# A vision block on one core: order, PSUM banks and token halves of the last three steps

## The edit

Up to step 14 nothing changes. The last steps get four alterations, and two branches of the last image work by token halves.

- VectorE takes the statistics of y directly behind the sum y in steps 15 and 16 (images 13 and 14), where they stood behind the last cap, a turn of values and a maximum. In step 17 the sum and statistics of image 15 stand before the sum z of image 14.
- TensorE projects image 15 in step 17 before the sign product of image 14 rather than behind it, into banks 2 and 1 (one for each token half), and no longer waits for an earlier z.
- The transposes of y of images 13, 14 and 15 go to bank 0 and wait for the last upper maxima, not for the values' bank.
- For image 15 the sum y with its first statistics, the sum z and the store are made one token half at a time, with semaphores of their own for the first half; the sign product's halves go to banks 7 and 1.

No filler products are added to TensorE's program. The semaphores' declarations are left out.

```diff
@@ -177,6 +178,9 @@
         ps_z = bank[:, 7, :].rearrange("p (t d) -> p t d", t=T)
         ps_y = bank[:, 7, :].rearrange("p (t d) -> p t d", t=T)
         ps_qk = [bank[:, 7 - i, :].rearrange("p (t s) -> p t s", t=T) for i in range(2)]
+        ps_y_last = (bank[:, 2, 0:D], bank[:, 1, 0:D])
+        ps_z_last = (bank[:, 7, 0:D], bank[:, 1, 0:D])
+        ps_yt_last = bank[:, 0, :].rearrange("p (c s) -> p c s", c=T)
         ps_w = bank[:, 7, :].rearrange("p (c o) -> p c o", c=T)
 
 
...
@@ -334,6 +342,11 @@
                                      ).then_inc(st_in[n % ST_RING][hf], 16)
 
             def store_z(n):
+                if n == IMAGES - 1:
+                    for t in range(T):
+                        sp.wait_ge(z_done if t else top_z_done, n + 1 if t else 1)
+                        sp.dma_start(out[n, t * P:(t + 1) * P, :], z[:, n % 2, t, :]).then_inc(z_out[n % 2], 16)
+                    return
                 need(sp, z_done, n + 1)
                 sp.dma_start(out[n:n + 1].rearrange("a (t p) d -> p (a t) d", p=P),
                              z[:, n % 2, :, :]).then_inc(z_out[n % 2], 16)
@@ -413,8 +426,8 @@
                         store_z(i - 3)
                     if live(i + 4):
                         load_rows(i + 4)
-            for s in range(2):
-                sp.wait_ge(z_out[s], 16 * IMAGES // 2)
+            sp.wait_ge(z_out[0], 16 * IMAGES // 2)
+            sp.wait_ge(z_out[1], 16 * (IMAGES // 2 + 1))
 
 
         @block.gpsimd
@@ -642,7 +655,7 @@
             def copy_yt(n):
                 act.wait_ge(yt_done, n + 1)
                 need(act, ffn_done, n)
-                nc.scalar.copy(yn_t[:, :, :], ps_yt).then_inc(yt_copied, 1)
+                nc.scalar.copy(yn_t[:, :, :], ps_yt_last if n >= IMAGES - 3 else ps_yt).then_inc(yt_copied, 1)
 
             act.wait_ge(warmed, 1)
             nc.scalar.activation(first[:, :], first[:, :], ACT.Copy)
@@ -801,6 +814,15 @@
                                     attn[:, c, :, :, :].rearrange("p q x d -> p (q x d)")).then_inc(at_done, 1)
 
             def add_y(n):
+                if n == IMAGES - 1:
+                    dve.wait_ge(yn_done, T * (n - 1))
+                    for t in range(T):
+                        dve.wait_ge(proj_done if t else top_proj_done, n + 1 if t else 1)
+                        nc.vector.tensor_tensor(y[:, n % 2, t, :], ps_y_last[t], h_ring[:, n % H_RING, t, :],
+                                                ALU.add).then_inc(y_done if t else top_y_done, 1)
+                        dve.wait_ge(y_done if t else top_y_done, n + 1 if t else 1)
+                        nc.vector.bn_stats(stats2[:, t, :], y[:, n % 2, t, :]).then_inc(stats2_done, 1)
+                    return
                 dve.wait_ge(proj_done, n + 1)
                 need(dve, yn_done, T * (n - 1))
                 nc.vector.tensor_tensor(y[:, n % 2, :, :], ps_y, h_ring[:, n % H_RING, :, :],
@@ -808,7 +830,7 @@
 
             def measure_y(n):
                 dve.wait_ge(y_done, n + 1)
-                for t in range(T):
+                for t in range(T if n < IMAGES - 1 else 0):
                     nc.vector.bn_stats(stats2[:, t, :], y[:, n % 2, t, :]).then_inc(stats2_done, 1)
                 need(dve, shift2_done, n)
                 for t in range(T):
@@ -816,8 +838,14 @@
                     nc.vector.bn_aggr(mv2[:, t, :], stats2[:, t, :]).then_inc(mv2_done, 1)
 
             def add_z(n):
+                need(dve, z_out[n % 2], 16 * (n // 2))
+                if n == IMAGES - 1:
+                    for t in range(T):
+                        dve.wait_ge(ffn_done if t else top_ffn_done, n + 1 if t else 1)
+                        nc.vector.tensor_tensor(z[:, n % 2, t, :], ps_z_last[t], y[:, n % 2, t, :],
+                                                ALU.add).then_inc(z_done if t else top_z_done, 1)
+                    return
                 dve.wait_ge(ffn_done, n + 1)
-                need(dve, z_out[n % 2], 16 * (n // 2))
                 nc.vector.tensor_tensor(z[:, n % 2, :, :], ps_z, y[:, n % 2, :, :], ALU.add).then_inc(z_done, 1)
 
             nc.vector.memset(first[:, :], 0.0).then_inc(warmed, 1)
@@ -862,6 +890,9 @@
                 if i == 1:
                     copy_signs()
 
+                if i == LAST - 1:
+                    add_y(i - 2)
+                    measure_y(i - 2)
                 if live(i - 3):
                     add_z(i - 3)
                 if live(i - 1):
@@ -875,15 +906,17 @@
                 if live(i):
                     max_lo(i, 2)
 
-                if live(i - 2):
+                if live(i - 2) and i < LAST - 1:
                     add_y(i - 2)
+                    if i >= LAST - 3:
+                        measure_y(i - 2)
                 if live(i - 1):
                     cap(i - 1, 3)
                 if live(i - 1):
                     turn_values(i - 1, 2)
                 if live(i):
                     max_hi(i, 3)
-                if live(i - 2):
+                if live(i - 2) and i < LAST - 3:
                     measure_y(i - 2)
                 if live(i - 1):
                     turn_attn(i - 1, 0)
@@ -904,11 +937,13 @@
                                                    src[:, t, c * P:(c + 1) * P], ident[:, :])
                 last.then_inc(done, 1)
 
-            def product(dst, src_t, w, done):
+            def product(dst, src_t, w, done, top_done=None):
                 for t in range(T):
                     for c in range(T):
-                        last = nc.tensor.matmul(dst[:, t, :], src_t[:, c, t * P:(t + 1) * P], w[:, c, :],
+                        last = nc.tensor.matmul(dst[t], src_t[:, c, t * P:(t + 1) * P], w[:, c, :],
                                                 start=(c == 0), stop=(c == T - 1))
+                    if t == 0 and top_done:
+                        last.then_inc(top_done, 1)
                 last.then_inc(done, 1)
 
             def filters(n):
@@ -1055,12 +1090,21 @@
 
             def project(n):
                 pe.wait_ge(at_done, T * (n + 1))
+                if n == IMAGES - 1:
+                    pe.wait_ge(max_lo_done, NG * IMAGES)
+                    product(ps_y_last, a_t[:, n % 2, :, :], w_out, proj_done, top_proj_done)
+                    return
                 need(pe, z_done, upto(n - 1))
                 need(pe, v_copied, upto(n + 3))
-                product(ps_y, a_t[:, n % 2, :, :], w_out, proj_done)
+                product((ps_y[:, 0, :], ps_y[:, 1, :]), a_t[:, n % 2, :, :], w_out, proj_done)
 
             def turn_y(n):
                 pe.wait_ge(yn_done, T * (n + 1))
+                if n >= IMAGES - 3:
+                    pe.wait_ge(max_hi_done, NG * IMAGES)
+                    pe.wait_ge(yt_copied, n)
+                    turn(ps_yt_last, yn, yt_done)
+                    return
                 need(pe, o_turned, NG * upto(n + 1))
                 need(pe, rest_done, 2 * upto(n + 4))
                 turn(ps_yt, yn, yt_done)
@@ -1068,7 +1112,13 @@
             def feed_forward(n):
                 pe.wait_ge(yt_copied, n + 1)
                 need(pe, v_copied, upto(n + 4))
-                product(ps_z, yn_t, w_sign, ffn_done)
+                if n >= IMAGES - 2:
+                    pe.wait_ge(z_done, n)
+                if n == IMAGES - 1:
+                    pe.wait_ge(y_done, n + 1)
+                    product(ps_z_last, yn_t, w_sign, ffn_done, top_ffn_done)
+                    return
+                product((ps_z[:, 0, :], ps_z[:, 1, :]), yn_t, w_sign, ffn_done)
 
             pe.wait_ge(drawn, 2 * TAPS + 5)
             pe.wait_ge(band_ready, 1)
@@ -1104,6 +1154,8 @@
                     pe.wait_ge(signed, 1)
                     pe.wait_ge(v_copied, 3)
                     turn(ps_w, signs, turned)
+                if i == LAST - 1:
+                    project(i - 2)
                 if live(i - 3):
                     feed_forward(i - 3)
 
```

More of the change, by code:

```diff
@@ L61 @@
 ON_VECTOR = 2
+WHOLE = IMAGES - 3
 def live(n):
@@ L263, in build @@
         proj_done = sem("proj_done")
+        top_proj_done = sem("top_proj_done")
+        top_ffn_done = sem("top_ffn_done")
+        top_z_done = sem("top_z_done")
+        top_y_done = sem("top_y_done")
         y_done = sem("y_done")
```

## The program it belongs to

```python
def reference(x, scharr, W_dq, W_uq, W_dkv, W_uk, W_uv, W_o, weight):   # x: 16 x 3 x 256 x 256
    gray = einsum('bchw,c->bhw', x, GRAY_W)
    edges = conv(gray, scharr)                      # two 3x3 filters, padding SAME
    h = abs(edges).sum(axis=1) / 2                  # 16 x 256 x 256: tokens x features
    xn = layernorm(h)
    q, k, v = (xn @ W_dq) @ W_uq, (xn @ W_dkv) @ W_uk, (xn @ W_dkv) @ W_uv     # 16 heads of 16
    attn = softmax(causal(q @ k.T / 4)) @ v
    y = h + attn @ W_o
    return y + layernorm(y) @ sign(weight).T
```

## The kernel as it stood

| | |
|---|---|
| profiled execution | 436.89 us |
| its span on the core | 435.1 us |
| TensorE (PE) busy | 368.5 us, 85% |
| VectorE (DVE) busy | 288.9 us, 66% |
| ScalarE (ACT) busy | 238.9 us, 55% |
| GpSimd (POOL) busy | 172.0 us, 40% |
| PE busy and granted clock, 402 to 409 us | 7.00 us, 0.98 |
| PE busy and granted clock, 409 to 411.5 us | 1.08 us, 1.00 |
| PE busy and granted clock, 411.5 to 413.3 us | 0.00 us, 0.79 |
| PE busy and granted clock, 415 to 419 us | 3.78 us, 0.50 |
| PE busy and granted clock, 419 to 422 us | 1.97 us, 0.94 |
| PE busy and granted clock, 422 to 426 us | 0.00 us, 1.00 |
| PE busy and granted clock, 428 to 432 us | 3.73 us, 0.50 |
| last z addition (DVE, both halves) | 431.77 us, 0.69 us long |

### Profiler output for the unedited kernel

How to read it: one execution, slowest core, us unless ns; L and a number is a source line. 1 busy time by engine, 2 the same in 40 slices (tenths; PEclk the granted TensorE clock), 3 DMA queues, 4 the chain that set the end, 5 groups by cost and what they waited for, 6 DMA issues and landing times.

```text
span 435.1 us, 9881 instructions
## 1 busy us (share of the span) xinstructions
PE 368.5 (85%) x3545; PEld 261.5 (60%) x3588; DVE 288.9 (66%) x539; ACT 238.9 (55%) x408; POOL 172.0 (40%) x367
## 2 busy tenths in 40 slices
PE   0335686999999999999999999999999989796764
PEld 0122364666676767676767676767676757574442
DVE  2224176886868687868686868686878776775520
ACT  2123425666767676767676767676757563534301
POOL 7032022545554546454545454545434323212200
PEclk9998669799999999999999999999999989898975
DMA  5966797959596878787878787675753534200000
GB/s 173 226 157 149 181 257 203 269 171 257 174 245 187 230 209 220 208 223 202 219 202 223 202 224 201 199 210 160 203 151 102 145 108 132 88 27 1 26 24 24
DMA packets 72266, 74.13 MB, mean 170 GB/s; under 512 B 6387, under 2 KB 66075, under 8 KB 72219
## 3 DMA queue, kind: packets, MB, share of 16 engines
q1 hardware_dynamic: 71355, 73.11, 61.5%
q10 hardware_dynamic: 864, 0.39, 0.3%
HBM read 51.98 MB, written 21.04 MB: 168 GB/s over the span
## 4 chain that ended last, share of the span: by engine, by line
PE 75%; DMA 7%; issue 5%; ACT 5%; DVE 4%; SPq 1%; POOL 1%; ACTq 0%; POOLq 0%
PE bank L910 14%; PE bank L1034 8%; PE bank L971 7%; PE bank L921 7%; PE bank L998 6%; PE bank L947 4%; PE bank L937 4%; PE bank L903 4%; PE bank L956 3%; PE bank L973 3%; PE bank L1037 3%; PE bank L1000 3%; PE bank L1015 3%; PE bank L984 3%; DMA q_st<-top_rows 3%
## 5 line engine op out<-in xcount | busy, mean ns | idle before, releaser
L628 ACT ACTIVATE probs<-bank 128x1024 f32<-128x1024 f32 x64 | 65.2, 1018 | 50.9 <-PE bank L1000 50.2
L774 DVE TENSOR_REDUCE top<-bank 128x4 f32<-128x1024 f32 x64 | 78.0, 1219 | 19.6 <-PE bank L973 19.5
L784 DVE TENSOR_TENSOR bank<-bank,cap_kq 128x512 f32<-128x512 f32 x64 | 44.7, 698 | 23.0 <-PE bank L1015 21.6
L971 PE MATMUL bank<-k_st,q_st 96*128 96x256 bf16 x256 | 48.3, 283 | 2.8 <-DMA k_st<-qk_parts 2.8
L921 PE MATMUL bank<-rows,band 102*32 102x256 f32 x512 | 34.1, 411 | 17.4 <-DMA rows<-gray_padded 17.4
L998 PE MATMUL bank<-q_st,k_st 99*128 99x256 bf16 x256 | 47.3, 278 | 1.0 <-DMA q_st<-top_rows 0.8
L1034 PE MATMUL bank<-probs,v_ring 128*32 128x256 f32 x512 | 42.4, 403 | 3.9 <-DVE rest L761 1.9
L779 DVE TENSOR_REDUCE top<-bank 128x4 f32<-128x512 f32 x64 | 41.6, 649 | 0.0
L471 POOL TENSOR_SCALAR var<-mv 128x2 f32<-128x2 f32 x16 | 3.6, 227 | 95.2 <-DVE mv L816 95.2
L633 ACT ACTIVATE probs<-bank 128x512 f32<-128x512 f32 x64 | 38.0, 594 | 3.8 <-DVE bank L784 3.6
L791 DVE STREAM_TRANSPOSE u<-bank 128x256 f32<-128x256 f32 x64 | 28.7, 448 | 11.1 <-PE bank L1037 5.9
(11 more groups left out here) (97 smaller groups left out, 750.9 us busy)
## 6 DMA issues: line engine op xcount, KB each, us to landing
x_sb<-in_x SPq DMA_DIRECT2D x16, 768.0 KB, 6.0
rows<-gray_padded SPq DMA_DIRECT2D x48, 256.0 KB
qk_parts<-parts SPq DMA_DIRECT2D x48, 256.0 KB, 3.1
q_st<-qk_parts SPq DMA_DIRECT2D x96, 128.0 KB, 3.0
k_st<-qk_parts SPq DMA_DIRECT2D x96, 128.0 KB, 3.0
gray_padded<-gray SPq DMA_DIRECT2D x16, 258.0 KB, 3.1
out_dram<-z SPq DMA_DIRECT2D x16, 256.0 KB, 3.0
rows<-gray_padded SPq DMA_DIRECT2D x32, 24.0 KB
```

The costliest lines, as they stand in the source:

```text
L628: nc.scalar.activation(probs[:, g, :, 0:S], ps_k0, ACT.Exp, scale=SCALE).then_inc(exp0_done, 1)
L774: nc.vector.tensor_reduce(top[:, 1, g // 2, :, g % 2], ps_hi, AX.X, ALU.max, negate=True).then_inc(max_hi_done, 1)
L784: nc.vector.tensor_tensor(ps_k1, ps_k1, cap_kq[:, :].unsqueeze(1).to_broadcast([P, G, P]), ALU.min).then_inc(capped, 1)
L971: nc.tensor.matmul(ps_hi[:, i, :], q[:, hh, P:S], k[:, hh, :], start=(i == b * two), stop=False, skip_group_check=True)
```

## Forecast, written ahead of the run

The prediction took the last 45 us as a chain of dependent small work, timed by order and granted clock; gains of 4.6 + 1.9 + 0.65 + 0.4, about 7.5 us, gave 428.1 us, range 425.5 to 431.5.

## Timing with the edit

Faster: a run takes 3.0% less time than it did.

The changed kernel takes 421.78 us, the median of four runs (420.27 to 423.64), against 434.75 us for the kernel before (433.43 to 436.83, four runs). The ratio is 0.970, with a 95% interval of 0.964 to 0.976: 13 us faster, where 7.5 were forecast.

What follows compares the result with a forecast made beforehand.

Steps and rivals of the forecast that it cites:

- the early statistics: Step 16: y's normalization leaves ScalarE's way before the cap, so the exponential behind it ends near 396.4, not 398.31: 1.9 us.
- the halves: Last image by token halves: about 0.3 us saved at the last sum y and 0.35 at the last sum z.
- The wait ahead of the last projection: Step 17: last projection begins 6.4 us sooner but, after idle time, takes 3.8 us instead of 1.98, leaving 4.6 us.
- no engine is full there: Last 45 us: the pipeline runs empty, no engine is full, and order and the granted clock set the time.
- The statistics of image 14: They move ahead too, but delay the last cap by as much, so nothing was counted.
- The clock of the last transpose and sign product: Last sign product, 3.79 us at half clock: shorter idle time ahead puts a part at full clock, 0.4 us.
- The other side: Statistics brought forward delay caps and values, losing 1.9 us; only 4.6 less 1 remains, 432 us; within 1% 0.13.

## Looking back

### Why the forecast had the right direction and too small a size

The forecast was a gain of 7.5 us in 435.55, that is 428.1 us, with 425.5 to 431.5 as the range. The kernel took 421.78 us, against 434.75 before, a ratio of 0.970.

**The main cause.** The tail, counted from the sum y of image 13 to the end, took 45.4 us before and 32.8 after, and in it the projection of the last image begins 10.6 us sooner. Its input is ready 4.1 us sooner, because y's statistics stand directly behind the sum y in steps 15 and 16, which also removes TensorE's idle time of 2.8 us ahead of the transpose of image 13 and the half clock behind it; and the projection no longer stands for 6.5 us behind its input, waiting for the sign product of image 14 and its sum z. With the statistics alone put back the tail grew by 6.0 us, of which 1.2 are the clock of the last sign product; with the order of step 17 alone put back it grew by 3.5, of which 1.6 are that clock. So by these traces the early statistics are the larger part, 4.8 us against 1.9. The two together gain 9.0 us (12.6 less the halves and the last clock), so about 2.3 us are lost only when both are put back.

**The wait ahead of the last projection, forecast as 6.4 us less 1.8 for a projection at half clock: right in the sum, not right as a separate gain.** In the traces the two terms are 6.5 and 1.5 us. But with only the order put back, the kernel lost about 1.9 us and not 5 (without the clock of the last sign product): the sign product of image 14 begins 6 us sooner than before all the same (19.40 instead of 25.45 us into the tail), since step 16 runs sooner and its statistics come early, so the projection behind it waits for little more than one product, and then runs in 2.0 us instead of 3.5. The two parts remove much the same waiting; what they gain together cannot be split as the forecast did.

**The early statistics, forecast as 1.9 us: the step that failed most.** They gave 4.1. What the forecast named came out at its size: y's normalization left ScalarE's way, and the exponential behind the next cap began 0.03 us behind the cap's end instead of 1.97. But the forecast let that cap (VectorE's minimum of scores and mask) begin where it had begun, 5.4 us behind the start of the sum y of image 13; it began at 4.6, since the statistics now fill time in which VectorE had been idle. So TensorE's next block of work, which waits for that exponential, began 2.7 us sooner instead of 1.9. The forecast also left out the clock of that block: from its start to the sum z of image 13 the same work took 5.6 us before and 4.1 after, with a granted clock of 0.57 in its first 3.3 us before and 1.00 after. It had started from "no engine is full there", but TensorE was busy for 3.29 of those 3.30 us and for 7.00 of the 7 us from 402 to 409, so its clock did set the time of that stretch. That was no chance of one execution: all six traces with early statistics show 1.00 there, both traces without them show half clock (0.57 and 0.50). With only the transposes' bank put back the clock stayed at 1.00 and the kernel lost 0.5 us, so it was the order of VectorE's work and not the bank.

**The statistics of image 14, forecast as nothing gained.** The forecast saw that they delay the last cap by as much as they come sooner. They do delay the last values by 0.7 us, but the gain of 4.2 us at the sum z of image 13 is still 4.1 when the last projection's input is ready. Before, GpSimd began the last normalization of attention 0.56 us behind VectorE's reciprocals for it (412.11 and 411.55 us), after its work on the statistics of image 14; that work is out of the way now, and the wait is 0.09 us (405.81 and 405.72). And the sign product of image 14 comes forward, as told above.

**The halves, forecast as 0.65 us: half their size.** They are worth 1.3 us between the traces before and after (sum y 0.3, statistics 0.3, sum z 0.3, store 0.45), and with the last image made whole again the tail grew by about 1.4 us beside the clock of the last two products. The forecast forgot the statistics, whose first half now runs under the projection, and the store: from the end of the last sum z to the end of the span are 2.6 us with one store of 256 KB and 2.2 with two of 128 KB.

**The clock of the last transpose and sign product, forecast as 0.4 us: over five times that in one trace, twice that in another.** In the first trace it gave 2.25 us (the transpose 0.65 instead of 1.11, the product 1.99 instead of 3.78), in a second trace of the same kernel 0.8 (0.66 and 3.42); with only the transposes' bank put back it was 0.66 and 1.99 again. A wait put in ahead of the last transpose, from 2.1 to 3.55 us of idle time, cost 1.6 us in time and 1.6 in clock; but the second trace lost the clock behind an idle time of 1.00 us, so the idle time alone does not decide. What does was not settled, so the 1.85 us beyond the forecast in the first trace are not shown to belong to the change; the second trace has 0.4 beyond it. The Trainium skill, in "TensorE: Matmul & The Clock Gate", section "What's actually happening", says that the throttled clock is the default, that activity releases it, and that the same kernel changes clock at different points from run to run. On the last point this case's traces agree: 1.99 and 3.42 us for the last eight products of one kernel.

**The sum.** In the first trace 4.1 + 6.5 - 1.5 + 1.3 + 2.25 is 12.6 us, the gain of the tail; the second trace gives 10.85. The same terms stood in the forecast as 1.9 + 6.4 - 1.8 + 0.65 + 0.4. The medians differ by 13.0, but they hold the unchanged beginning too, which varies by more than what is left: over eight traces the tail began between 384.7 and 390.7 us.

**The other side.** The forecast's way to a small gain was that the early statistics delay caps and values by the microsecond that they take. In step 15 the cap did come 0.7 us later, but the maximum behind it only 0.1, as VectorE had idle time between them. In step 16 the last values lost 0.7 us against the work ahead of them, which is small beside the 4.2 us gained by then. The 432 us of that case also left out, without a reason, the 1.05 us that the forecast counted for the halves and the last clock.

### What to carry to other kernels

Where a pipeline runs empty, place the small reduction on which a long chain hangs directly behind its input, and look at what that makes of TensorE's idle time: here a move of 1 us of statistics removed 2.8 us of idle time and a block at half clock. Two repairs that remove waits for the same late operand don't add up; undo each alone before putting a price on it. Compare such changes from a landmark inside the kernel, since the unchanged beginning varied by 6 us, and take a second trace before crediting a full clock to the change.

### What the runs showed of the hardware

The clock fell or stayed for different lengths of idle time ahead of the last transpose. TensorE kept its full clock behind 2.14 us in two traces, the changed kernel's first and that with the bank put back (last sign product 1.99 us in both). It lost it under way behind 2.15 us with the statistics put back (3.19 us) and behind 2.74 us with the last image whole (3.05 us), and it lost it behind 1.00 us in the second trace of the changed kernel (3.42 us). In all of these the transpose directly behind the idle time still ran at full clock, 0.65 or 0.66 us, as it did behind 3.55 us with the added wait and 3.88 us with the old order of step 17 (sign products 3.58 and 3.57 us); the fall came in the products behind it. In the trace before the change the last transpose, behind an idle time of 4.46 us, ran at half clock too (1.11 us), and so did that of image 14 behind 2.62 us (1.11 us). So no length of idle time separates these cases.
